# Gate logits with the tokens stationary, and placement in five groups instead of four

### What is the reference?

```python
x = x + 0.5 * _L0_ffn_ref(_layernorm(x), L0_ffn_wg, L0_ffn_W, L0_ffn_b)      # route 0, experts with a capacity
x = x + _L0_attn_ref(_layernorm(x), ...)
x = x + 0.5 * _L0_ffn_ref(_layernorm(x), L0_ffn_wg, L0_ffn_W, L0_ffn_b)      # route 1
x = x + 0.5 * _L1_ffn_ref(_layernorm(x), ...)                                # route 2
x = x + _L1_attn_ref(_layernorm(x), ...)
x = x + 0.5 * _L1_ffn_ref(_layernorm(x), ...)                                # route 3

logits = xt @ wg                                   # 4096 x 8
idx = jnp.argmax(probs, axis=-1)                   # the expert of each token
locations = jnp.cumsum(mask, axis=0) - mask        # its place among the tokens of that expert
```

### What was edited?

The turned tokens become the stationary operand and the 8 gate columns move, one multiplication for each tile and half of the features, so the logits come out with the tokens on partitions; the copies of the logits and the transposes back are gone. The placement groups become 4, 4, 8, 8 and 8 tiles instead of four of 8. The layer norm groups become 4, 4, 4, 4, 8 and 8 instead of 4, 8, 8, 8 and 4. VectorE's order becomes: norm groups 0, 1 and 2, place 0, norm 3, place 1, norm 4, place 2, norm 5, place 3, place 4. ScalarE copies a turned pair one pair after it has normed it, where it was two; the deviation of a norm group is still taken ahead of the last two tiles of the group before, except for group 1. The buffers for the transposed logits are gone, and one mask shares memory with the tables of the tiles. The core of the diff:

```diff
@@ -27,8 +27,9 @@
 RW = D + 3
 REGION = T + P
 SPARE = E * REGION
+GROUPS = ((0, 4), (4, 8), (8, 16), (16, 24), (24, 32))
 GROUP = 8
-NG = NT // GROUP
+NG = len(GROUPS)
 CUTS = ((0, 4), (4, 8), (8, 16), (16, 24), (24, 32))
 H = 16
 DH = D // H
@@ -47,11 +48,11 @@
 ACT_KT = (1, 3, 5, 7, 9, 11, 13)
 DVE_KT = tuple(t for t in range(TB) if t not in ACT_KT)
 
-LN_ALL = ((0, 4), (4, 12), (12, 20), (20, 28), (28, 32))
+LN_ALL = ((0, 4), (4, 8), (8, 12), (12, 16), (16, 24), (24, 32))
 LN_HALF = ((0, 4), (4, 12), (12, 16))
 LN_REST = ((16, 20), (20, 24), (24, 28), (28, 32))
 
-LN_BASE = {"route0": 0, "attn": 5, "route1": 12, "route2": 17, "mixer": 22, "route3": 27}
+LN_BASE = {"route0": 0, "attn": 6, "route1": 13, "route2": 19, "mixer": 25, "route3": 31}
 
 ADD_BASE = {"attn": 0, "route2": NT, "mixer": 2 * NT}
 
@@ -148,7 +153,7 @@
-    k.CHOSEN = m.take("chosen_bf", [P, E, GROUP + 1], BF16)
+    k.CHOSEN = {n: m.take(f"chosen_bf{n}", [P, E, n + 1], BF16) for n in (GROUP // 2, GROUP)}

@@ -348,50 +351,50 @@
 
 def pe_route(k, r):
     nc, s = k.nc, k.s
-    pairs, at, g0 = NT // 2, r * NT // 2, r * NG
-    wg = k.WG[0 if r < 2 else 1]
     if r == 0:
         nc.tensor.wait_ge(s.consts, 1)
         nc.tensor.wait_ge(s.gates_in, 48)
-    for n in range(pairs + LAG + 2):
-        if n < pairs:
-            nc.tensor.wait_ge(s.xn, r * NT + 2 * n + 2)
-            if n >= 3:
-                nc.tensor.wait_ge(s.xtr, at + n - 2)
-            for i in range(2):
-                for c in range(KD):
-                    ins = nc.tensor.transpose(k.bank[n % 3][:, (2 * c + i) * P:(2 * c + i + 1) * P],
-                                              k.XN[:, 2 * n + i, c * P:(c + 1) * P], k.IDENT[:, :])
-            ins.then_inc(s.turned, 1)
-        p = n - LAG - 1
-        if 0 <= p < pairs:
-            nc.tensor.wait_ge(s.xtr, at + p + 1)
-            if p >= 2:
-                nc.tensor.wait_ge(s.lt, at + p - 1)
+    for n in range(NT // 2 + 2):
+        pe_route_pair(k, r, n)
+
+
+def pe_route_pair(k, r, n):
+
+    nc, s = k.nc, k.s
+    pairs, at, g0 = NT // 2, r * NT // 2, r * NG
+    wg = k.WG[0 if r < 2 else 1]
+    if n < pairs:
+        nc.tensor.wait_ge(s.xn, r * NT + 2 * n + 2)
+        if n >= 3:
+            nc.tensor.wait_ge(s.xtr, at + n - 2)
+        for i in range(2):
             for c in range(KD):
-                ins = nc.tensor.matmul(k.bank[3 + p % 2][0:E, 0:2 * P], wg[:, c, :],
-                                       k.XTR[:, p % 3, :, :, :].rearrange("p i k c -> p (i k c)")[:, c * 2 * P:(c + 1) * 2 * P],
+                ins = nc.tensor.transpose(k.bank[n % 3][:, (2 * c + i) * P:(2 * c + i + 1) * P],
+                                          k.XN[:, 2 * n + i, c * P:(c + 1) * P], k.IDENT[:, :])
+        ins.then_inc(s.turned, 1)
+    p = n - 1
+    if 0 <= p < pairs:
+        g = group_of(2 * p)
+        nc.tensor.wait_ge(s.xtr, at + p + 1)
+        if 2 * p == GROUPS[g][0] and g >= 2:
+            nc.tensor.wait_ge(s.pos, g0 + g - 1)
+        for i in range(2):
+            col = 2 * p + i - GROUPS[g][0]
+            for c in range(KD):
+                ins = nc.tensor.matmul(k.bank[6 + g % 2][:, col * E:(col + 1) * E], k.XTR[:, p % 3, c, i, :], wg[:, c, :],
                                        start=(c == 0), stop=(c == KD - 1))
-            ins.then_inc(s.logit, 1)
-        p = n - LAG - 2
-        if 0 <= p < pairs:
-            g = 2 * p // GROUP
-            nc.tensor.wait_ge(s.lt, at + p + 1)
-            if 2 * p % GROUP == 0 and g >= 2:
-                nc.tensor.wait_ge(s.pos, g0 + g - 1)
-            for i in range(2):
-                t = (2 * p + i) % GROUP
-                ins = nc.tensor.transpose(k.bank[6 + g % 2][:, t * E:(t + 1) * E], k.LT[r][:, p % 3, i * P:(i + 1) * P],
-                                          k.IDENT[0:E, 0:E])
-            ins.then_inc(s.lgt, 1)
-            if 2 * (p + 1) % GROUP == 0:
-                before = k.bank[5][:, 0:E * (GROUP + 1)].rearrange("p (e t) -> p e t", e=E)
-                nc.tensor.wait_ge(s.chosen, g0 + g + 1)
-                nc.tensor.matmul(before, k.UTRI[:, :], k.CHOSEN[:, :, :], start=True, stop=False)
-                for q in range(1, GROUP + 1):
-                    ins = nc.tensor.matmul(before[:, :, q:GROUP + 1], k.ONESB[:, :], k.CHOSEN[:, :, 0:GROUP + 1 - q],
-                                           start=False, stop=(q == GROUP))
-                ins.then_inc(s.counted, 1)
+        ins.then_inc(s.lgt, 1)
+    p = n - 2
+    if p >= 0 and 2 * p + 2 == GROUPS[group_of(2 * p)][1]:
+        g = group_of(2 * p)
+        size = GROUPS[g][1] - GROUPS[g][0]
+        chosen = k.CHOSEN[size]
+        before = k.bank[5][:, 0:E * (size + 1)].rearrange("p (e t) -> p e t", e=E)
+        nc.tensor.wait_ge(s.chosen, g0 + g + 1)
+        nc.tensor.matmul(before, k.UTRI[:, :], chosen[:, :, :], start=True, stop=False)
+        for q in range(1, size + 1):
+            ins = nc.tensor.matmul(before[:, :, q:size + 1], k.ONESB[:, :], chosen[:, :, 0:size + 1 - q], start=False, stop=(q == size))
+        ins.then_inc(s.counted, 1)
 
 
 def act_route(k, r):
@@ -401,29 +404,23 @@
     if r == 0:
         nc.scalar.wait_ge(s.consts, 1)
     act_deviation(k, n0, *LN_ALL[0])
-    for n in range(pairs + LAG + 2):
+    for n in range(pairs + 1):
         for t in (2 * n, 2 * n + 1) if n < pairs else ():
             g = next(i for i, (lo, hi) in enumerate(LN_ALL) if lo <= t < hi)
-            if t == LN_ALL[g][1] - 2 and g + 1 < len(LN_ALL):
+            if g >= 1 and t == LN_ALL[g][1] - 2 and g + 1 < len(LN_ALL):
                 act_deviation(k, n0 + g + 1, *LN_ALL[g + 1])
             if t == LN_ALL[g][0]:
+                if g == 1:
+                    act_deviation(k, n0 + g, *LN_ALL[g])
                 nc.scalar.wait_ge(s.scale, n0 + g + 1)
             act_normalise(k, t, k.XN[:, t, 0:D]).then_inc(s.xn, 1)
-        p = n - LAG
-        if 0 <= p < pairs:
+        p = n - 1
+        if p >= 0:
             nc.scalar.wait_ge(s.turned, at + p + 1)
             if p >= 3:
-                nc.scalar.wait_ge(s.logit, at + p - 2)
-            nc.scalar.activation(k.XTR[:, p % 3, :, :, :].rearrange("p i k c -> p (i k c)"), k.bank[p % 3][:, :],
+                nc.scalar.wait_ge(s.lgt, at + p - 2)
+            nc.scalar.activation(k.XTR[:, p % 3, :, :, :].rearrange("p k i c -> p (k i c)"), k.bank[p % 3][:, :],
                                  ACT.Copy).then_inc(s.xtr, 1)
-        p = n - LAG - 2
-        if 0 <= p < pairs:
-            nc.scalar.wait_ge(s.logit, at + p + 1)
-            if p >= 3:
-                nc.scalar.wait_ge(s.lgt, at + p - 2)
-            if p == 0 and r:
-                nc.scalar.wait_ge(s.stage_end, 5 * (0, 2, 3, 5)[r])
-            nc.scalar.activation(k.LT[r][:, p % 3, :], k.bank[3 + p % 2][0:E, 0:2 * P], ACT.Copy).then_inc(s.lt, 1)
     if r < 2:
         nc.scalar.wait_ge(s.gaps, NG * (r + 1))
         nc.scalar.activation(k.GAPS[:, :, :], k.GAPS[:, :, :], ACT.Exp).then_inc(s.exps, 1)
@@ -432,22 +429,24 @@
 def dve_route(k, r):
     nc, s = k.nc, k.s
     stage, n0 = f"route{r}", LN_BASE[f"route{r}"]
-    pairs = NT // 2
-    dve_statistics(k, stage, n0, *LN_ALL[0])
-    dve_scale(k, n0, *LN_ALL[0])
+    def norms(g):
+        dve_statistics(k, stage, n0 + g, *LN_ALL[g])
+        dve_scale(k, n0 + g, *LN_ALL[g])
+
+    norms(0)
+    norms(1)
+    norms(2)
     if r == 0:
         nc.vector.wait_ge(s.consts, 1)
         nc.vector.wait_ge(s.gates_in, 48)
-    for n in range(pairs + LAG + 2):
-        for t in (2 * n, 2 * n + 1) if n < pairs else ():
-            g = next(i for i, (lo, hi) in enumerate(LN_ALL) if lo <= t < hi)
-            if g + 1 < len(LN_ALL):
-                if t == LN_ALL[g][0]:
-                    dve_statistics(k, stage, n0 + g + 1, *LN_ALL[g + 1])
-                if t == LN_ALL[g][1] - 2:
-                    dve_scale(k, n0 + g + 1, *LN_ALL[g + 1])
-        if n - LAG - 1 > 0 and 2 * (n - LAG - 1) % GROUP == 0:
-            dve_place(k, r, 2 * (n - LAG - 1) // GROUP - 1)
+    dve_place(k, r, 0)
+    norms(3)
+    dve_place(k, r, 1)
+    norms(4)
+    dve_place(k, r, 2)
+    norms(5)
+    dve_place(k, r, 3)
+    dve_place(k, r, 4)
     if r < 2:
         nc.vector.wait_ge(s.exps, r + 1)
         k.vs.step(nc.vector.tensor_reduce(k.r_den[:, :], k.GAPS[:, :, :], AX_X, ALU.add))
@@ -464,34 +463,36 @@
 def dve_place(k, r, g):
 
     nc, s, step = k.nc, k.s, k.vs.step
-    lo, hi = g * GROUP, (g + 1) * GROUP
+    lo, hi = GROUPS[g]
+    size = hi - lo
+    chosen, LG, SC, TMP = k.CHOSEN[size][:, :, 0:size], k.LG[:, :, 0:size], k.SC[:, :, 0:size], k.TMP[:, :, 0:size]
     by_tile = lambda ap: ap.rearrange("p e t -> p t e")
-    over_e = lambda ap: ap[:, lo:hi].unsqueeze(1).broadcast_to([P, E, GROUP])
-    over_t = lambda ap, n=GROUP: ap.unsqueeze(2).broadcast_to([P, E, n])
-    lg = k.bank[6 + g % 2][:, 0:GROUP * E].rearrange("p (t e) -> p e t", e=E)
-    nc.vector.wait_ge(s.lgt, r * NT // 2 + (g + 1) * GROUP // 2)
```

(57 more changed lines are left out.)

### Where does the old version spend its time?

One profiled execution on the slowest core, in us unless ns is written; L12 is line 12 of the kernel. 1 busy time (PEld: TensorE's weight loads), 2 busy tenths in 40 slices (PEclk: granted clock), 3 DMA queues, 4 the chain that ended last, 5 costly groups with the idle time before them and its releaser, 6 DMA issues. The chain is left out here.

```text
span 1491.0 us, 29986 instructions
## 1 busy us (share of the span) xinstructions
PE 1081.4 (73%) x12088; PEld 890.1 (60%) x12088; DVE 959.2 (64%) x1541; ACT 809.8 (54%) x908; POOL 665.9 (45%) x648
## 2 busy tenths in 40 slices
PE   4454689468989989919988986374548955876597
PEld 2243575368888877608888883153218953542597
DVE  4212754799999974579999995222833437864265
ACT  5311444389999933249999995222623315553233
POOL 3744000736666630083666663744172430227244
PEclk9778699779999999969999998787768987997799
DMA  9667300402122100001212112275233441003343
GB/s 286 239 204 237 97 1 0 174 30 87 67 78 87 59 8 0 22 39 59 87 59 87 68 50 94 102 228 160 88 126 100 119 140 59 1 1 116 88 125 100
DMA packets 84587, 140.59 MB, mean 94 GB/s; under 512 B 10574, under 2 KB 71246, under 8 KB 79950
## 3 DMA queue, kind: packets, MB, share of 16 engines
q1 hardware_dynamic: 71396, 102.81, 21.8%
q0 software_dynamic: 13056, 35.87, 6.6%
HBM read 86.62 MB, written 56.27 MB: 96 GB/s over the span
## 5 line engine op out<-in xcount | busy, mean ns | idle before, releaser
L1176 ACT ACTIVATE b_signs<-b_q_everywhere,normed 128x2048 bf16<-128x2048 f32 x224 | 429.8, 1992 | 23.7 <-PE banks L1086 20.7
L1086 PE MATMUL banks<-b_value_parts,b_signs 128*128 128x102 bf16 x8192 | 392.1, 208 | 38.7 <-DVE b_signs L1316 36.1
L1086 PEld LDWEIGHTS banks<-b_value_parts,b_signs 128*128 128x128 bf16 x8192 | 375.9, 97 | 61.8 <-DVE b_signs L1316 56.0
L1316 DVE TENSOR_SCALAR b_signs<-b_q_everywhere,normed 128x2048 bf16<-128x2048 f32 x288 | 395.9, 1435 | 1.6 <-PE banks L1086 1.6
L548 POOL DMA_INDIRECT moe_slots<-normed,slot_of_token x128 | 124.9, 976 | 39.3 <-issue 33.2
L363 PE MATMUL banks<-identity,normed 128*128 128x128 f32 x256 | 50.4, 331 | 65.4 <-ACT normed L339 49.1
L1374 POOL TENSOR_TENSOR normed<-b_sums,normed 128x16 f32<-128x16 f32 x32 | 35.0, 1095 | 135.0 <-DVE b_sums L1327 135.0
L1350 POOL TENSOR_TENSOR b_signs<-b_signs,normed 128x1024 f32<-128x1024 f32 x8 | 22.0, 2756 | 161.5 <-DVE normed L1266 161.1
L312 DVE BATCH_NORM_STATS2 ln_stats<-residual 128x6 f32<-128x256 f32 x192 | 73.8, 419 | 18.5 <-DMA bg<-in_bg 7.5
L1078 PE MATMUL banks<-normed,ones_bf 128*128 128x408 bf16 x128 | 29.0, 350 | 69.6 <-DVE normed L1284 69.6
L363 PEld LDWEIGHTS banks<-identity,normed 128*128 128x128 f32 x256 | 32.6, 164 | 73.1 <-ACT normed L339 54.5
(11 more groups left out here) (253 smaller groups left out, 2451.1 us busy)
## 6 DMA issues: line engine op xcount, KB each, us to landing
b_q_everywhere<-q_rows SPq DMA_DIRECT2D x32, 1024.0 KB, 4.8
normed<-expert_rows SPq DMA_DIRECT2D x9, 1024.0 KB, 10.1
d_rows<-moe_slots SPq DMA_DIRECT2D x40, 129.5 KB, 2.1
f_rows<-moe_slots SPq DMA_DIRECT2D x40, 129.5 KB, 2.2
moe_slots<-a_empty SPq DMA_DIRECT2D x8, 518.0 KB, 8.5
a_rows<-moe_slots SPq DMA_DIRECT2D x16, 259.0 KB, 3.7
moe_empty_slots<-a_empty SPq DMA_DIRECT2D x8, 518.0 KB, 5.5
moe_slots<-moe_empty_slots SPq DMA_DIRECT2D x1, 4144.0 KB
```

Source lines behind the costliest of these rows:

```text
L1086: ins = nc.tensor.matmul(banks[qt // QPB][:, qt % QPB * VP:(qt % QPB + 1) * VP], t.SG[:, (hh * TB + kt) % RING, qt * P:(qt + 1) * P], t.VO ...
L1176: nc.scalar.activation(t.SG[:, g % RING, :], t.QB[:, hh % 2, :], ACT.Sign, bias=t.NKT[:, kt, hh % H:hh % H + 1]).then_inc(s.sign_a, 1)
L1316: nc.vector.tensor_scalar(t.SG[:, g % RING, :], t.QB[:, hh % 2, :], t.KTM[:, kt, hh % H:hh % H + 1], 2.0, ALU.is_gt, ALU.mult).then_inc(s. ...
```

### What were the times without the change?

| | |
|---|---|
| time, median of 3 runs | 1492.74 us (1490.67 to 1496.39) |
| the profiled execution's own time | 1492.52 us |
| its span in the profile | 1491.0 us |
| busy TensorE, VectorE, ScalarE, GpSimd | 1081.4, 959.2, 809.8, 665.9 us |
| scatter transfers (L548), 128 of them | 124.9 us busy on GpSimd |
| share of the chain that ended last, L548 | 1.8% |

### What was predicted before the run?

Each routing stage was taken as bound by one chain from statistics to 32 GpSimd scatters issued one after the other. Stage terms 0 + 0 + 4.5 - 2 gave about +2.5 us: 1495 us, range 1485 to 1505.

### What happened to the run time?

Slower: a run takes 2.4% more time than it did.

| | before | after |
|---|---|---|
| time, median | 1492.67 us (1488.62 to 1498.03, 8 runs) | 1528.64 us (1525.87 to 1534.07, 8 runs) |
| ratio | | 1.0239, 95% interval 1.0218 to 1.026 |
| span of the profiled run | 1491.0 us | 1532.3 us |

The account below looks back on a forecast made before the run.

Parts of the forecast that it names:

- The mechanism in routing: Fourth routing stage, second alike: first scatter at 13.4 us instead of 22.9, gain 9.5; GpSimd idling gives back 9.3, about 0 net.
- the ring: Fourth routing stage: third group's slots ready near 30.9 us; GpSimd idles about 6.7 us there and 1.5 before the fourth group.
- its way to a slower end: All four routing stages: whole-tile weight loads make each late group another 1 to 2 us later, giving 1503 us; slower 0.22.
- The third stage: Third routing stage: additions precede statistics; scattering starts at 18.5 us, idle gaps 14 to 19, end near 79, 4.5 later.
- The first stage: First routing stage: gain of about 2 us, its first tiles being normed while the gate weights still arrive.

### Why was the prediction wrong?

The forecast was no change (1495 us, 1485 to 1505); the kernel took 1528.64 us where it had taken 1492.67. The main cause is the new list of layer norm groups and VectorE's new order, in two places. About 16 us is lost in the mixer, which reads the same list: with its old groups put back the kernel took 1512.49 us. The other 19 us is lost in routing, where VectorE takes the statistics of the next norm group in front of the placement that GpSimd waits for: with the old norm groups and order put back there too, and the logits and placement groups left as changed, the kernel took 1493.55 us.

**The step that was missing: who else reads the list.** The prediction summed the four routing stages and put the rest of the program at nothing. The mixer takes its norm groups from the same constant. Its deviation on ScalarE waited 21.9 us for VectorE's statistics instead of 7.8, and the stage took 114.3 us instead of 94.4. The diff shows no line of the mixer's functions, only its number in `LN_BASE`; but the name of the changed constant stands in both of them.

**The mechanism in routing was right, its size was not.** The prediction said that scattering would start 9.5 us earlier and that the gain would be given back, because VectorE does the statistics of tiles 16 to 23 before it places tiles 8 to 15. That is what the trace shows. It put the start of the first scatter of the fourth stage at 13.4 us after the stage's start and it was 14.3; it put the third group's slots at 30.9 and they came at 33.7. It estimated 1.1, 6.7 and 1.5 us of idle GpSimd ahead of the second, third and fourth groups, 9.3 in all; the waits were 1.04, 8.16 and 3.08, or 12.3. The start 0.9 us later than forecast and the 3.0 us of longer waits are why the last scatter of that stage started 3.9 us later than before instead of at the same time.

**The term that was too small: the ring.** The slots of one group follow those of the group before through a ring of engines: VectorE finishes one group's slots and only then takes the next statistics, ScalarE waits for them with its deviation before it normalises the last two tiles of the next group, TensorE turns these and forms their logits, and VectorE places the group. The forecast's own figures make this ring about 12 us (eight scatters at about 1.3 each and 1.5 idle ahead of the fourth group); in the fourth stage it was 13.5, for the third group and again for the fourth. TensorE set the pace in it: successive pairs were turned 2.5 us apart, at 1383.58 and 1386.05, where ScalarE's normalising of two tiles (1.08) and its copy of the turned pair (0.57) make 1.7. In the second, third and fourth routing stages the granted clock was 0.50 to 0.52, the 1.2 GHz level, where it had been 0.71 to 0.77, and the eight matmuls of a pair, like their weight loads, took 1.7 to 1.8 us. The prediction named longer weight loads as its way to a slower end, at 1 to 2 us for each late group; the slots of each of the two late groups came about 1.5 us further behind those of the group before than forecast, so that rival had the size, but it was left out of the sum. The Trainium skill ("TensorE: Matmul & The Clock Gate", section "LDWEIGHTS (loading the stationary operand)") says that a weight load takes time by its columns and not by its rows. The trace agrees in direction: in the second routing stage before the change, a load of 8 columns and 128 rows took 89 ns on average, one of 128 columns and 8 rows 135, and one of 128 columns and 128 rows 160. With the tokens stationary every load there has 128 columns, and the loads of that stage were busy 41.06 us instead of 16.59. The clock has a part in that: the loads for turning the tiles, which did not change, went from 160 to 234 ns.

**Neither the clock nor the form of the logits was the cause alone.** With the new form alone in the kernel before, the clock in the second routing stage fell to 0.50 and the kernel took 1492.42 us, ratio 0.9992 with an interval from 0.9969 to 1.0014. With the new groups and order but the old form, the clock was 0.74 and the kernel took 1530.95 us, with the mixer's groups put back. In the new order the new form is even worth 18.5 us: from the turning of tiles 14 and 15 to the third group's logits it took 5.1 us instead of 8.0. But once the order has closed the ring, the low clock lengthens it. With TensorE filled with matmuls whose result nobody reads, the third group's slots of the second stage came 11.0 us after the second's instead of 13.5 where the clock was near full level.

**The third stage** was forecast 4.5 us later, and its last scatter started 8.9 us later (82.7 against 73.8 us into the stage). The prediction counted the addition that precedes each tile's statistics there, and its first scatter, at 18.5 us, was right (18.75); but GpSimd's waits were 2.92, 11.84 and 6.74 us, 21.5 in all, where it had 14 to 19.

**The first stage** was forecast 2 us better and was 2.2 us worse. The prediction counted early slots as a gain, but the scatters of that stage wait for the clearing of the slots in HBM: the first slots were there at 25.98 us, and the transfer that clears them released GpSimd at 34.56, where the slots before the change had released it at 35.86. Behind that GpSimd waited 0.41 and 3.03 us for the late third and fourth groups.

**What the change could have been.** With the statistics of each later norm group taken one step earlier, ahead of a placement for which VectorE waits anyway, and the mixer's groups put back, the kernel took 1482.51 us, ratio 0.9927 to the kernel before (0.9911 to 0.9944). GpSimd's wait ahead of the third group in the second stage was 4.95 us instead of 8.09, the next one was gone, and slots came 10.2 us apart instead of 13.5, with the clock still at 0.50. So the early placement can pay, but not by itself: in the old order with the old norm groups it left the time at 1493.55 us. The other way to open the ring, moving ScalarE's deviation behind the tiles that the next group needs, was not run.

**What stays open.** With TensorE filled, its clock in the second stage rose from 0.50 to 0.63, and the kernel took 1516.36 us against 1512.49 without the filling. The filling takes time of its own, so what the half clock costs the whole kernel in the changed order was not separated. The two profiled runs differ by 41.3 us, of which routing and the mixer make 39.0; the medians differ by 36.0, because the profiled run of the changed kernel, at 1533.59 us, was 5 us above its median.

### What carries over to other kernels?

Before a constant is changed, look up every function that reads it: a tiling list that two stages share moves both. When work is cut into smaller groups so that a consumer can start early, compare the period of the ring of engines that makes one group (here 13.5 us) with the consumer's time for it (10.5 us), and write down for every engine what stands in its list ahead of the step that is waited for. A long piece whose result is needed later belongs into a wait of its own engine, not between the inputs and the step that releases the consumer.

### What did the runs show of the hardware?

In the first routing stage of the changed kernel the profile records a granted TensorE clock of 1.00, and in the second 0.50, yet TensorE's busy time for the same work is the same in both:

```profile
5.00:80.00 75.00, 41.88 (x229) 41.20 (x229) 27.49 (x132) 29.20 (x57) 39.51 (x47) 1.00 0.82 255
911.00:980.00 69.00, 41.90 (x229) 41.06 (x229) 27.45 (x132) 27.93 (x56) 34.55 (x44) 0.50 0.31 107
```

By the durations the first stage ran at the lower level too: the eight logit matmuls of a pair took 1.71 us in both, and 0.96 in the kernel with TensorE filled, where its clock was near full level. The Trainium skill ("TensorE: Matmul & The Clock Gate", section "Seeing it yourself") warns that recorded clock events on trn2 have been unreliable; these two rows agree. The other surprise is how low the clock stayed: with the tokens stationary and the gate moving it was 0.50 through the second stage, with TensorE busy 41.90 of 69.00 us; with the gate stationary it was 0.77, with TensorE busy 31.86 of 62.90 us.
